# The transposed x kept in a PSUM bank of its own, and six banks for the mixing

## The edit

The transposes of x write a bank x_bank of its own, which stays valid until the last product of the tile has read it; the products take x from that bank, not from x_rep (the copy to x_rep stays, as source of the DMAs). The transposes wait for the copy and for the products of the tile before. The mixing goes round six banks, with rounds of 6 and 5. The first tile's x goes to a bank of the mixing and is read from x_first as before. The transposes, the copy, the products and layer 1's matmuls are placed two steps later; relu and the sum of layer 1 stay where they were.

```diff
-X_T = 8
-X_REP = 9
-PRODUCT = [14, 16, 18, 20, 22]
-LAYER1 = [16, 18, 20, 22, 24]
+X_T = 10
+X_REP = 11
+PRODUCT = [16, 18, 20, 22, 24]
+LAYER1 = [18, 20, 22, 24, 26]
...
-USES = [(p, s, use) for p in range(2) for s in range(STEPS)
-        for use in (["x_t"] if s == X_T else []) + list(range(ED))]
-ROUNDS = [7, 7, 6, 6, 7, 7, 7, 6, 6, 7]
+USES = [(p, s, use) for p in range(2) for s in range(STEPS) for use in range(ED)]
+ROUNDS = [6, 6, 6, 5, 6, 6, 6, 5, 6, 6, 6]
...
+        x_bank = ps("x_bank")
-        by_age = [banks[k] for k in BANK_OF[-max(ROUNDS):]]
+        by_age = [x_bank] + [banks[k] for k in BANK_OF[-max(ROUNDS):]]
...
-        banks_rolled = [bank for bank in banks
-                        if bank.name not in {bank_of(p, X_T, "x_t").name for p in range(2)}]
+        banks_rolled, first_x_bank = banks[0:J], banks[J]
...
-                dest = x_rep if due(tile) else x_first
-                nc.scalar.activation(dest[:], bank_of(par, X_T, "x_t")[:],
-                                     ACT.Copy).then_inc(s_x_rep, 1)
+                dest, x_t = (x_rep, x_bank) if due(tile) else (x_first, first_x_bank)
+                nc.scalar.activation(dest[:], x_t[:], ACT.Copy).then_inc(s_x_rep, 1)
...
-                    shifted, x = rolled[rows, j], x_rep[rows]
+                    shifted, x = rolled[rows, j], x_bank[rows]
...
-                x_t = bank_of(p, X_T, "x_t")
+                x_t = first_x_bank if isinstance(tile, int) and tile == -2 else x_bank
                 pe.wait_ge(s_staged, tile + 3)
-                bank_free(tile, p, X_T, "x_t")
+                if live(tile):
+                    pe.wait_ge(s_x_rep, tile + 2)
+                    pe.wait_ge(s_z1, J * (tile + 2))
```

More of the change, by code:

```diff
@@ L668, in bank_free @@
                         return
-                    exists = live(was + 2 if use_was == "x_t" else was)
-                    if exists and BANK_OF[n - back] == BANK_OF[n]:
+                    if live(was) and BANK_OF[n - back] == BANK_OF[n]:
                         break
@@ L673, in bank_free @@
                     return
-                if use_was == "x_t":
-                    pe.wait_ge(s_x_rep, was + 3)
-                elif s_was % WAYS == 0:
+                if s_was % WAYS == 0:
                     pe.wait_ge(s_added_v, UNITS * was + PER_STEP * (s_was // WAYS + 1)
```

## The program it belongs to

```python
e = jnp.stack([tbl_0[ids[:, 0]], tbl_1[ids[:, 1]], ...], axis=1)     # 512 x 32 x 32
def _cin_forward(inputs, filters):
    x0 = inputs
    prev = inputs
    outs = []
    for W in filters:
        z = jnp.einsum('bhd,bmd->bhmd', x0, prev)
        b, h, m, d = z.shape
        z = z.reshape(b, h * m, d)
        cur = jnp.einsum('bpd,pn->bnd', z, W[0])
        cur = jax.nn.relu(cur)
        prev = cur
        outs.append(cur)
    result = jnp.concatenate(outs, axis=1)
    return jnp.sum(result, axis=-1)
...
h = jnp.concatenate([z, dense_ctx], axis=1)
h = jnp.maximum(h @ W_top1 + b_top1, 0.0)
h = jnp.maximum(h @ W_top2 + b_top2, 0.0)
y = h @ W_top3
```

## The kernel as it stood

| what | before |
|---|---|
| time, median of 3 | 966.96 us (966.08 to 968.65) |
| the profiled execution, its time and its span | 965.86 us, 964.0 us |
| TensorE matmul busy | 909.9 us, 94% |
| VectorE busy | 768.9 us, 80% |
| ScalarE busy | 640.5 us, 66% |
| GpSimd busy | 757.0 us, 79% |
| layer-1 products on VectorE (L531, x_rep) | 155, 887 ns mean |
| adds of the mixing on VectorE (L577) | 1984, 340 ns mean |
| granted TensorE clock | 0.993 of full speed |

### One profiled run, no edit

How to read it: one execution, slowest core, us unless ns; L and a number is a source line. 1 busy time by engine, 2 the same in 40 slices (tenths; PEclk the granted TensorE clock), 3 DMA queues, 4 the chain that set the end, 5 groups by cost and what they waited for, 6 DMA issues and landing times.

```text
span 964.0 us, 18073 instructions
## 1 busy us (share of the span) xinstructions
PE 909.9 (94%) x3610; PEld 662.6 (69%) x3610; DVE 768.9 (80%) x2358; ACT 640.5 (66%) x2191; POOL 757.0 (79%) x421
## 2 busy tenths in 40 slices
PE   0389999999999999999999999999999999999998
PEld 0167777677777777777677777777777767777674
DVE  4058888889888888898888888888878788888993
ACT  2047677667767776677677767776776767677573
POOL 7658888787888888898988888988876767676671
PEclk9799999999999999999999999999999999999999
DMA  5022221112222111122221111222111111111000
GB/s 190 12 60 55 55 56 44 30 38 52 54 54 54 46 41 40 40 54 54 54 54 43 41 40 41 54 54 54 52 47 32 38 39 52 52 52 52 1 1 0
DMA packets 33574, 45.29 MB, mean 47 GB/s; under 512 B 11057, under 2 KB 13873, under 8 KB 33426
## 3 DMA queue, kind: packets, MB, share of 16 engines
q1 hardware_dynamic: 29458, 42.97, 16.0%
q0 software_dynamic: 4096, 2.11, 1.6%
HBM read 6.43 MB, written 0.00 MB: 7 GB/s over the span
## 4 chain that ended last, share of the span: by engine, by line
PE 84%; DVE 8%; issue 4%; POOL 3%; DVEq 0%; DMA 0%; ACT 0%; POOLq 0%
PE bank L739 22%; PE bank L741 22%; PE bank L740 22%; PE acc L726 14%; DVE acc_v L577 4%; POOL rows L315 3%; DVE z L531 2%; PE bank L688 2%; PE bank L803 1%; DVE sum L259 1%; DVE sum_v L259 0%; DVE sums L642 0%; PE bank L798 0%; PE bank L703 0%; PE bank L782 0%
## 5 line engine op out<-in xcount | busy, mean ns | idle before, releaser
L343 POOL TENSOR_TENSOR acc_p<-acc_p,terms 128x1024 f32<-128x1024 f32 x223 | 549.4, 2463 | 148.2 <-ACT terms L461 144.7
L577 DVE SCALAR_TENSOR_TENSOR acc_v<-bank,scale,acc_v 128x128 f32<-128x128 f32 x1984 | 534.8, 340 | 133.5 <-PE bank L741 133.0
L461 ACT ACTIVATE terms<-bank,scale 128x128 f32<-128x128 f32 x1792 | 488.1, 383 | 205.1 <-PE bank L741 195.7
L739 PE MATMUL bank<-w_hi,cur_hi 128*128 128x512 f32 x1024 | 469.9, 459 | 2.9 <-DVE acc_v L577 2.8
L741 PE MATMUL bank<-w_hi,cur_lo 128*128 128x512 f32 x1024 | 405.8, 396 | 0.0
L740 PE MATMUL bank<-w_lo,cur_hi 128*128 128x512 f32 x1024 | 404.8, 395 | 0.0
L739 PEld LDWEIGHTS bank<-w_hi,cur_hi 128*128 128x128 f32 x1024 | 192.8, 188 | 86.2 <-DVE acc_v L577 38.6
L740 PEld LDWEIGHTS bank<-w_lo,cur_hi 128*128 128x128 f32 x1024 | 193.5, 189 | 75.9 <-issue 37.1
L741 PEld LDWEIGHTS bank<-w_hi,cur_lo 128*128 128x128 f32 x1024 | 192.9, 188 | 46.7
L726 PE MATMUL acc<-z,w 128*128 128x512 f32 x320 | 166.0, 602 | 10.7 <-DVE z L531 6.7
L531 DVE TENSOR_TENSOR z<-rolled,x_rep 128x512 f32<-128x512 f32 (+1 forms) x155 | 137.4, 887 | 3.1 <-DMA rolled<-x_rep 1.2
(11 more groups left out here) (60 smaller groups left out, 213.1 us busy)
## 6 DMA issues: line engine op xcount, KB each, us to landing
rolled<-x_rep SPq DMA_DIRECT2D x496, 64.0 KB, 2.0
rolled<-x_rep SPq DMA_DIRECT2D x31, 192.0 KB
w<-in_w SPq DMA_DIRECT2D x1, 2048.0 KB, 8.5
rows<-in_tbl,ids_sb POOLq DMA_INDIRECT x64, 2.5
w_top_sb<-in_w_top SPq DMA_DIRECT2D x2, 512.0 KB, 8.9
next_rows<-in_tbl,next_ids POOLq DMA_INDIRECT x64, 2.6
w<-in_w_forth SPq DMA_DIRECT2D x1, 320.0 KB, 3.3
w_back<-in_w_back SPq DMA_DIRECT2D x1, 320.0 KB, 3.6
```

Source lines behind the costliest of these rows:

```text
L343: nc.gpsimd.tensor_tensor(acc4_p[:, par], acc4_p[:, par], terms[:, place], ALU.add).then_inc(s_added_p, 1)
L461: last = nc.scalar.activation(dest[:, c, hh], bank[:, N2 * hh:N2 * (hh + 1)], ACT.Copy, scale=scale[:, par, h, d:d + 1])
L577: nc.vector.scalar_tensor_tensor(out=total, in0=src, scalar=x_h, in1=total, op0=ALU.mult, op1=ALU.add).then_inc(s_added_v, 1)
L739: nc.tensor.matmul(bank[:], hi, w2_hi[:, g], start=True, stop=False)
```

## Timing with the edit

Faster: a run takes 1.3% less time than it did.

| | before | after |
|---|---|---|
| time, median | 966.99 us (4 runs, 966.08 to 968.65) | 954.44 us (4 runs, 953.59 to 955.27) |
| ratio, 95% interval | | 0.9868 (0.9851 to 0.9885) |
| the profiled execution, span | 964.0 us | 951.8 us |
| TensorE / VectorE / ScalarE / GpSimd busy | 909.9 / 768.9 / 640.5 / 757.0 us | 908.1 / 727.3 / 640.2 / 725.2 us |
| granted TensorE clock | 0.993 | 0.991 |

The kernel became 12.5 us faster. TensorE does the same 3610 matmuls at the same clock, so the time came out of its waits.

What follows compares the result with a forecast made beforehand. The prediction took TensorE to bound the loop. From 967 us it took 1.3 us for the earlier first mixing and 7 us for shorter products, and added 1 us for fewer banks: 960 us, range 953 to 968.

Steps and rivals of the forecast that it cites:

- TensorE bounds the loop, and about 16 us of true waiting are all that can be won: TensorE's loop: 27.2 us of work a tile against a mean of 27.7 us; only the waiting, 16 us in all, can go.
- A product that reads x from PSUM falls to 680 ns: Layer 1's products on VectorE: 680 ns each instead of 925 ns, 0.25 us less four times a tile.
- The shorter products carry the gain, 5 to 8 us: TensorE's waits for long VectorE products: shortening these wins 5 to 8 of the 16 us, entered as 7 us.
- The shift brings 1.3 us before the first mixing: Second tile's layer 1 leaves the front of the first mixing, where TensorE waits 2.70 us; about 1.3 us goes.
- Six banks just fit, 1 us: Five-bank round of the mixing: a bank is wanted after 2.1 us and comes free at 1.9 us; 1 us allowed in all.
- The kernel ends slower if the fit fails, at 973 us: Bank waits in the mixing: 0.4 us more in each of 32 tiles, 13 us against 7 gained; slower given 0.15.

## Looking back

### Why the prediction was right on the time and wrong on the cause

The main cause of the measured gain is the shift: moving the products and layer 1's matmuls two steps later, and nothing else, took the kernel from 966.6 to 951.6 us (ratio 0.9844, 0.9828 to 0.9861), more than the whole change does (967.0 to 954.4 us). In the kernel before, VectorE's work beside the mixing crowds into neighbouring steps of the pipeline, its adds of the mixing run late, and TensorE waits 8.0 us for banks and sums behind them; 6.1 us more it waits for single products that an add of GpSimd held up. The shift ends nearly all of both. The PSUM read that gives the change its name brings only 1.4 us in the kernel after (955.8 us with the products reading SBUF again, 954.4 us with PSUM; the intervals of the two overlap). The bank that it needs costs 4.1 us: 955.8 us against 951.7 us with the shift alone, seven banks and products from SBUF. So the kernel after is 2.8 us slower than the shift alone.

The prediction gave 960 us (953 to 968); 954.4 us was measured. That the range held is luck in part: taken in the order shift, lost bank, PSUM read, the kernels with one part at a time went from 967.0 to 951.7, 955.8 and 954.4 us, so of the three terms that were added up the products' (-7 us) measured -1.4 us, the shift's (-1.3 us) -15.4 us, and the lost bank's (+1 us) +4.1 us. Point by point:

- *TensorE bounds the loop, and about 16 us of true waiting are all that can be won.* This held to some 2 us. A tile's TensorE work is 27.2 us, and the shortest tiles measured with their whole work are 27.17 to 27.18 us. With GpSimd's adds cut to two elements (which leaves most of the odd steps' terms out of the result) nearly all tiles take that, and the kernel takes 949.2 us, 17.9 us less than before.
- *A product that reads x from PSUM falls to 680 ns.* This held: 677 ns against 925 ns, on the 116 full products between 100 and 900 us. The reason, GpSimd's adds, was not worked out in the prediction; it is shown by the kernel with those adds cut short, where products with both operands in SBUF take 708 ns. Nor was sum_v's 779 ns, which the prediction set beside it, a matter of its two SBUF operands alone: in the kernel after it still reads both from SBUF and takes 424 ns, because it no longer meets an add of GpSimd.
- *The shorter products carry the gain, 5 to 8 us.* This is the step that failed. With everything else of the change in place and the products reading SBUF again, they take 896 ns and the kernel 955.8 us, so their length is worth 1.4 us there. Their length mattered at the old steps only: there the change without the shift took 959.0 us (four runs from 956.6 to 962.4 us), 8.1 us less than the kernel before. The PSUM read and the shift end the same waits, and whichever comes second finds little left.
- *The shift brings 1.3 us before the first mixing.* That wait did fall, from 2.70 to 1.41 us. But the shift was priced at the start alone. In the kernel before, VectorE has sum_v (a running sum of layer 2) and cur_lo (the low part of layer 1's result) at step 12 and a product and sum (the running sum of layer 1) at step 14, and TensorE waits 8.0 us over the whole run at steps 15 and 0, 1.3 us of it for sum and nearly all the rest for banks that are read late. The shift takes the product out of step 14. With the products and layer 1 alone shifted, these waits and the 6.1 us for z at step 2 fall to 1.3 us in all.
- *Six banks just fit, 1 us.* The mechanism was right and the size wrong, 4.1 us. In the kernel after a five-bank round meets step 10 in every second tile. The second of that step's units gives its last matmul at 459.40 us, VectorE's eight adds run from 459.94 to 462.10 us, and the bank is wanted at 461.74 us (0.70 us behind 461.04). It comes at 461.89 us. The prediction counted 1.9 us from the last matmul and left no room for the start of the adds. The unit that wants it and the next lose some 0.25 us together in each of 16 tiles (such a tile takes 27.42 us and the other 27.18 us), 3.6 us over the run. A little more comes in the last tile, where VectorE's 3.9 us reduction for the top layers now holds TensorE 2.2 us instead of 1.5 us.
- *The kernel ends slower if the fit fails, at 973 us.* The fit did fail, but by 0.25 us in every second tile and not by 0.4 us in each, and against a gain twice as large.

The timeline of TensorE and VectorE in the kernel after shows the short round (start us, us; PEld is the weight load):

```profile
459.40 0.40 PE L739 MATMUL bank<-w_hi,cur_lo 128*128 128x512 f32 x1
...
459.94 2.16 DVE L576 SCALAR_TENSOR_TENSOR acc_v<-bank,scale,acc_v 128x128 f32<-128x128 f32 x8 [0.79 <-PE bank L739]
...
461.04 0.40 PE L737 MATMUL bank<-w_hi,cur_hi 128*128 128x512 f32 x1
...
461.89 0.19 PEld L737 LDWEIGHTS bank<-w_hi,cur_hi 128*128 128x128 f32 x1 [0.43 <-DVE acc_v L576]
461.90 0.50 PE L737 MATMUL bank<-w_hi,cur_hi 128*128 128x512 f32 x1
```

The crowded steps of the kernel before, in VectorE's timeline: from 525.13 us on it has no idle time, and each run of adds starts later against TensorE than the one before: 0.54, 1.06 and 1.52 us behind the start of its step's last matmul (at 522.51, 525.33 and 528.14 us).

```profile
523.05 2.16 DVE L577 SCALAR_TENSOR_TENSOR acc_v<-bank,scale,acc_v 128x128 f32<-128x128 f32 x8 [0.33 <-PE bank L741]
525.13 0.74 DVE L259 SCALAR_TENSOR_TENSOR sum_v<-acc_v,sum_v 128x256 f32 x1
525.79 0.68 DVE L546 SCALAR_TENSOR_TENSOR cur_lo<-acc,cur_hi 128x512 fp32r<-128x512 f32 x1
526.39 2.15 DVE L577 SCALAR_TENSOR_TENSOR acc_v<-bank,scale,acc_v 128x128 f32<-128x128 f32 x8
528.46 0.68 DVE L531 TENSOR_TENSOR z<-rolled,x_rep 128x512 f32<-128x512 f32 x1
529.06 0.68 DVE L259 SCALAR_TENSOR_TENSOR sum<-acc,sum 128x512 f32 x1
529.66 2.15 DVE L577 SCALAR_TENSOR_TENSOR acc_v<-bank,scale,acc_v 128x128 f32<-128x128 f32 x8
```

What is shown and what is argued: that the products' and layer 1's place carries the gain is shown by the run with these constants alone. That crowding makes the waits for banks is shown by moving sum_v alone to step 8, which took the waits at steps 15 and 0 from 8.0 to 2.1 us, with 1.6 us of the rest for sum; the kernel then took 962.1 us. The waits for z at step 2 stayed there (6.5 us), so they are not the crowding's doing.

How the shift ends those is seen in all 31 tiles of the traces, though not why. In the kernel before, four products at step 0 began 0.28 to 0.35 us behind the start of an add of GpSimd and took 2.60 to 2.67 us; a fifth, at 171.18 us, began under an indirect DMA instruction of GpSimd, which an add followed, and took 3.44 us. TensorE waited for all five. With the shift no add that was still running had begun less than 1.14 us before such a product, so the longest took 1.83 us, although the median rose from 1.00 to 1.47 us. This was just enough: in 17 of the 31 tiles layer 1 begins 0.10 to 0.11 us after its product's end. What set the two engines in this order was not tested, so the gain at step 2 is measured and its cause is open.

### What to carry to other kernels

Price each part of a change by itself, and above all the constants that "only" make room for it: here the shift by two steps was worth 15.4 us, more than the change that it came with. Where one engine bounds the loop, add up its true waits first and ask of each part which of these waits it ends; two parts that end the same waits do not add up. For buffers in rotation, count from the last write to the first read as well as the reads, since a fit of 0.2 us was lost in that gap.

### What the runs showed of the hardware

An elementwise operation of VectorE with both inputs in SBUF was held by GpSimd's add of 128x1024 elements (2.4 us) when it came after the add had begun: the case at 723.89 us of the kernel before lasted 2.67 us and ended 0.55 us after the add. All 50 products of that kernel that began more than 0.1 us behind the start of such an add and while it ran ended 0.55 to 0.56 us after the add's end; those that began with the add or up to 0.05 us behind its start took their usual 0.67 to 0.68 us. The same product with one input in PSUM took 667 to 690 ns in all 155 cases of the kernel after, 78 of them (of those between 100 and 900 us) under an add of GpSimd. The Trainium skill, page "SBUF — State Buffer", section "Who interferes with whom", says that a VectorE instruction with two SBUF inputs contends with a GpSimd instruction that reads SBUF; the traces agree, with 1.02 us against 0.69 us for products that overlap an add and those that do not. The hold was felt on the other side too: with the products alone put back on SBUF in the kernel after, GpSimd's adds took 2435 ns in the mean against 2399 ns, and its indirect DMA instructions for the later blocks 1121 against 959 ns.
